# First FFN: down-projections as seven-product blocks, sums of weights by two DMAs and one addition

### Which function is being tuned?

```python
x = x + attn(cond(x))            # cond: 512x512 and gated LoRA; attn: see below
x = x + ffn(cond2(x))            # cond2: 512x512 and LoRA per sequence; ffn: SwiGLU of 1376 with LoRA

def attn(h):                     # the part that the change touches is ffn_out
    approx_out = ...             # seven 128 -> 512 products
    ffn_out = silu(h @ ffn_gate_w.T) * (h @ ffn_up_w.T) @ ffn_down_w.T     # 512 -> 1248 -> 512
    return approx_out + ffn_out
```

### Which lines change?

The first eight down-chunks are made in four blocks of seven products (`("d", k)`, two after chunk 3, two after chunk 7), whose moving operands are the eight chunks of the gated product g and sums of them. VectorE makes the sums (`g_sum`, `g_sum4`), ScalarE and VectorE split them (`g_hi1`, `g_lo1`), and VectorE adds each block's four results to X (`x_out`). The last two chunks stay plain (`tail`). The four sums of weights of a block are now made by one plain DMA, one accumulating DMA and one addition on VectorE (`sums1`). At the end of the FFN the splits of the LoRA weights come ahead of `x1(0)`, that of the fourth S2 piece behind it. Blocks number 14 instead of 10, the pieces and their slots follow, PSUM banks are dealt out anew, G has 14 places instead of 12 (DW is now two of them), and the LoRA B weights are loaded later. The second FFN's code is the same, with the index of the FFN dropped from its helpers; its outputs use other banks.

```diff
+BLOCKS = [("u", 0), ("u", 1), ("u", 2), ("u", 3), ("d", 0), ("d", 1), ("u", 4), ("u", 5), ("u", 6), ("u", 7),
+          ("d", 2), ("d", 3), ("u", 8), ("u", 9)]
+TAIL = 8
...
+P_BLOCK = []
+for _q in range(len(BLOCKS)):
+    P_BLOCK.append(len(SLOT))
+    SLOT += [0, 1] if _q % 2 == 0 else [3, 2]
+P_TAIL = len(SLOT)
+P_S13 = P_TAIL + 2
+P_S2 = P_S13 + 1
+P_W2 = P_S2 + 4
+SLOT += [0, 1, 2, 3, 0, 1, 2, 3, 0, 1, 2]
...
-        DOWNB = ((4, 5, 6, 7), (0, 1, 2, 3))
+        DOWNB = ((2, 3, 6, 7), (4, 5, 0, 1))
...
-        BASE2 = ((5, 6, 7, 0), (2, 3, 4, 5))
+        BASE2 = ((3, 6, 7, 4), (0, 1, 2, 3))
...
+            def sums_by_dma(q):
+
+                k, n, at = q % 2, q // 2 + 1, SUM_AT[q % 2]
                 pool.wait_ge(sum_in[k], 16 * n)
-                pool.dma_start(raw_flat[:, at:at + 768], parts[c][:, 1024:1792], accum_op=ALU.add).then_inc(sum_two[k], 16)
-                pool.wait_ge(sum_two[k], 16 * n)
-                pool.dma_start(raw_flat[:, at + 512:at + 1024].rearrange("p (a n) -> p a n", a=2),
-                               raw_flat[:, at + 256:at + 512].unsqueeze(1).to_broadcast([P, 2, 256]),
-                               accum_op=ALU.add).then_inc(sums_in, 16)
...
+                pool.dma_start(raw_flat[:, at:at + 768], parts[q][:, 1024:1792], accum_op=ALU.add).then_inc(sum_two[k], 16)
...
+            def enter_down(q):
+
+                copy_ab1(q, *b_free(q - 2))
+                part1_hi1(q + 1, p4_done, q)
+                g_first(q)
+                copy_e1(q)
+                g_later(q, 2)
+                copy_ab1(q + 1, *b_free(q - 1))
+                copy_bc1(q, *c_free(q - 1))
+                part2_hi1(q + 1)
+                g_later(q, 3)
...
-            x1_hi(0)
-
             act.wait_ge(lora_a_in, 16 * BATCH)
             for h in range(HALVES):
                 copy(a2_part(h, 0), a2_raw(h)).then_inc(hi_lora, 1)
+            x1_hi(0)
...
+            def sums1(q):
+                a = SUM_AT[q % 2]
+                two = raw_flat[:, a + 512:a + 1024].rearrange("p (a n) -> p a n", a=2)
+                three = raw_flat[:, a + 256:a + 512].unsqueeze(1).to_broadcast([P, 2, 256])
+                dve.wait_ge(sum_two[q % 2], 16 * (q // 2 + 1))
+                V.tensor_tensor(two, two, three, ALU.add).then_inc(sums_in, 1)
...
+            def g_sum(c):
+
+                if c % 2 == 0:
+                    dve.wait_ge(g_mul[0], c + 1)
+                    dve.wait_ge(g_mul[1], c + 1)
+                    V.tensor_tensor(T[:, 6, :], T[:, 2, :], T[:, 7, :], ALU.subtract).then_inc(g_summed, 1)
+                else:
+                    dve.wait_ge(g_mul[1], c + 1)
+                    dve.wait_ge(g_ready, event(c, 0) + 1)
+                    V.scalar_tensor_tensor(T[:, 6, :], T[:, 6, :], -1.0, T[:, 3, :], ALU.mult, ALU.subtract)
+                    V.tensor_tensor(T[:, 7, :], T[:, 3, :], T[:, 7, :], ALU.subtract).then_inc(g_summed, 1)
+
+            def g_sum4(c):
+                dve.wait_ge(g_ready, event(c, 2) + 1)
+                V.scalar_tensor_tensor(T[:, 2, :], T[:, 6, :], -1.0, T[:, 2, :], ALU.mult, ALU.subtract).then_inc(g_summed, 1)
...
+            def block1(q):
+                up = is_up(q - 1)
+                c = number(q - 1) if up else None
+                pair = up and c < TAIL and c % 2
+                if first_down(q):
+                    g_sum(c)
+                    mul0_1(c)
+                    sums1(q + 1)
+                    part1_lo1(q + 1)
+                    g_lo1(c, 1)
+                    g_lo1(c, 2)
+                    g_sum4(c)
+                    add_b1(q)
+                    g_lo1(c, 3)
+                else:
+                    if not up:
+                        x_out(q - 1, "c")
+                    else:
+                        mul0_1(c)
+                        if c < TAIL:
+                            g_sum(c)
+                    sums1(q + 1)
+                    part1_lo1(q + 1)
+                    if up and c >= TAIL:
+                        g_lo1(c, 0)
+                        g_lo1(c, 1)
+                    elif up:
+                        g_lo1(c, c % 2)
+                    add_b1(q)
+                    if pair:
+                        g_lo1(c, 2)
+                        g_sum4(c)
+                if not is_up(q):
+                    x_out(q, "a")
+                add_d1(q)
+                if pair and not first_down(q):
+                    g_lo1(c, 3)
+                part2_lo1(q + 1)
+                if is_up(q):
+                    mul1_1(number(q))
+                else:
+                    x_out(q, "d")
+                    x_out(q, "b")
...
-            for k in range(4):
+            def s2_lo(k):
                 dve.wait_ge(hi_w, P_S2 + k + 1)
                 rows, cols = LO_A if k < 3 else LO_B, slice(k * D, (k + 1) * D)
                 V.tensor_tensor(S2[rows, cols], raw_slot(P_S2 + k)[rows], f32(S2[rows, cols]), ALU.subtract).then_inc(w_ready, 1)
+
+            for k in range(3):
+                s2_lo(k)
...
-            x1(0)
             for h in range(HALVES):
                 dve.wait_ge(hi_lora, h + 1)
                 lo(a2_part(h, 1), a2_raw(h), a2_part(h, 0)).then_inc(lora_ready, 1)
+            x1(0)
+            s2_lo(3)
             for k in range(KC):
                 w_lo(P_W2 + k, W2[k])
             x1(1)
...
+            def block1(q):
+                p6_1(q)
+                p5_1(q, copied_e, q)
+                p2_1(q)
+                p7_1(q)
+                if q < LAST and not first_down(q + 1):
+                    p1_1(q + 1, *a_free(q - 1))
+                p3_1(q)
+                p4_1(q)
+
+            def enter_down(q):
+
+                p1_1(q, *a_free(q - 2))
+                p5_1(q, copied_e, q)
+                p1_1(q + 1, *a_free(q - 1))
+                p6_1(q)
+                p2_1(q)
+                p7_1(q)
+                p3_1(q)
+                p4_1(q)
+
+            def tail(h, j):
+                c = TAIL + j
+                pe.wait_ge(w_ready, P_TAIL + j + 1)
+                pe.wait_ge(g_ready, event(c, h) + 1)
+                for o in range(KC):
+                    mm = product(PB[DOWNB[h][o]], tail_w(j), tail_g(c, h), chunk(o), j == 0, c == C1 - 1)
+                    if c == C1 - 1:
+                        mm.then_inc(down1_done, 1)
...
-            for c in range(6, 9):
-                fast_chunk(0, c, nothing, next_free=(silu[0], unit(0, c - 1) + 1))
-            fast_chunk(0, 9, nothing)
+            for q in range(1, LAST + 1):
+                (enter_down if first_down(q) else block1)(q)
             for h in range(HALVES):
-                for j in range(5):
-                    down(0, h, j, down1_done)
+                for j in range(C1 - TAIL):
+                    tail(h, j)
```

More of the change, by code:

```diff
@@ L333, in build, with par @@
         MERGE_HALF, MERGE_FULL = 6, 17
[L335 to L351, removed]
+        def par(c):
+            return place(c)[1] % 2
@@ L361, in full_w, with g_of, is_up, number @@
-        def full_w(s, j):
-            return DW[:, j] if j < 2 else wu_at(2 * PLANE * (1 - s) + 2 * N * (j - 2))
+        def g_of(c, h):
+            return G[:, 2 * place(c)[1] + h]
+        def full_w(j):
+            return DW[:, j] if j < 2 else wu_at(2 * N * (j - 2))
+        def is_up(q):
+            return BLOCKS[q][0] == "u"
+        def number(q):
+            return BLOCKS[q][1]
+        def first_down(q):
+            return q <= LAST and not is_up(q) and is_up(q - 1)
+        def a_free(q):
+            return (silu[0], number(q) + 1) if is_up(q) else (out_a, number(q) + 1)
@@ new lines, in copy_ab1, with copy_bc1, copy_e1 @@
+            def copy_ab1(q, free, n):
+                act.wait_ge(free, n)
+                act.wait_ge(p1_done, q + 1)
+                copy(PB[BANK_B[0][q % 2]], PB[BANK_A[0][q % 2]]).then_inc(copied_ab, 1)
+            def copy_bc1(q, free, n):
+                act.wait_ge(free, n)
+                act.wait_ge(p6_done, q + 1)
+                copy(PB[BANK_C[0]], PB[BANK_B[0][q % 2]]).then_inc(copied_bc, 1)
+            def copy_e1(q):
+                if q:
+                    act.wait_ge(added_d, q)
+                act.wait_ge(p5_done, q + 1)
+                copy(T[:, 4, :], PB[BANK_E[0]]).then_inc(copied_e, 1)
@@ new lines, in silu1, with g_hi1 @@
+            def silu1(q, h):
+                if is_up(q):
+                    c = number(q)
+                    act.wait_ge((p2_done, p3_done)[h], q + 1)
+                    if c:
+                        act.wait_ge(g_mul[h], c)
+                    nc.scalar.activation(T[:, h, :], PB[(BANK_A, BANK_B)[h][0][q % 2]], ACT.Silu).then_inc(silu[h], 1)
+            def g_hi1(c, e=0):
+                if c >= TAIL:
+                    act.wait_ge(g_mul[e], c + 1)
+                    hi = copy(tail_g(c, e)[:, 0, :], T[:, 2 + e, :])
+                elif e == 0:
+                    act.wait_ge(g_summed, 3 * (c // 2) + 1)
```

(145 more changed lines are left out.)

871 lines of the change are left out of this document (446 added, 425 removed).

### What does the profiler show before the change?

How to read it: one execution, slowest core, us unless ns; L and a number is a source line. 1 busy time by engine, 2 the same in 40 slices (tenths; PEclk the granted TensorE clock), 3 DMA queues, 4 the chain that set the end, 5 groups by cost and what they waited for, 6 DMA issues and landing times.

```text
span 450.3 us, 5498 instructions
## 1 busy us (share of the span) xinstructions
PE 446.6 (99%) x2033; PEld 368.8 (82%) x2033; DVE 287.5 (64%) x415; ACT 196.2 (44%) x302; POOL 38.2 (8%) x57
## 2 busy tenths in 40 slices
PE   9999999999999999999999999999999999999997
PEld 7788888888888888888888888888888888888886
DVE  5756699655655345566676246989863468897631
ACT  6364442345553124656444337465641124665300
POOL 1004210252100121210000000000000000000000
DMA  8407730138721777670531010122101132122022
GB/s 283 147 0 219 186 58 1 51 100 177 183 39 47 223 142 170 154 166 25 170 111 47 17 45 3 64 79 58 55 34 26 68 95 64 47 53 65 1 97 89
DMA packets 21866, 41.22 MB, mean 92 GB/s; under 512 B 2704, under 2 KB 5536, under 8 KB 21840
## 3 DMA queue, kind: packets, MB, share of 16 engines
q1 hardware_dynamic: 16416, 32.25, 22.5%
q0 software_dynamic: 5424, 8.63, 11.1%
HBM read 36.15 MB, written 2.10 MB: 85 GB/s over the span
## 4 chain that ended last, share of the span: by engine, by line
PE 99%; DVE 0%; issue 0%
PE PS L1316 18%; PE PS L1317 18%; PE PS L1318 18%; PE PS L1454 13%; PE PS L1455 13%; PE PS L1453 13%; PE PS L1541 1%; PE PS L1379 1%; PE PS L1330 0%; PE PS L1600 0%; PE PS L1611 0%; PE PS L1610 0%; PE PS L1554 0%; PE PS L1328 0%; PE PS L1598 0%; PE PS L1562 0%
## 5 line engine op out<-in xcount | busy, mean ns | idle before, releaser
L1454 PE MATMUL PS<-HT,WU 128*128 128x512 f32 x266 | 103.6, 389 | 0.0
L1453 PE MATMUL PS<-HT,WU 128*128 128x512 f32 x266 | 103.6, 389 | 0.0
L1455 PE MATMUL PS<-HT,WU 128*128 128x512 f32 x266 | 103.5, 389 | 0.0
L1455 PEld LDWEIGHTS PS<-HT,WU 128*128 128x128 f32 x266 | 49.9, 188 | 10.4
L1453 PEld LDWEIGHTS PS<-HT,WU 128*128 128x128 f32 x266 | 50.0, 188 | 10.3
L1454 PEld LDWEIGHTS PS<-HT,WU 128*128 128x128 f32 x266 | 50.0, 188 | 10.2
L431 ACT ACTIVATE WU<-raw 128x256 fp32r<-128x256 f32 (+2 forms) x48 | 42.0, 883 | 33.4 <-DMA raw<-raw 12.4
L811 DVE TENSOR_TENSOR WU<-raw,WU 128x256 fp32r<-128x256 f32 (+2 forms) x49 | 48.5, 996 | 12.0 <-ACT WU L431 11.6
L811 DVE TENSOR_TENSOR G<-T,G 128x1024 fp32r<-128x1024 f32 (+1 forms) x33 | 33.7, 1030 | 27.8 <-ACT G L431 27.3
L431 ACT ACTIVATE PS<-PS 128x512 f32<-128x512 f32 x38 | 22.1, 583 | 58.9 <-PE PS L1455 58.1
L1316 PE MATMUL PS<-G,DW 128*128 128x512 f32 (+1 forms) x122 | 47.1, 386 | 0.0
(11 more groups left out here) (175 smaller groups left out, 687.8 us busy)
## 6 DMA issues: line engine op xcount, KB each, us to landing
raw<-in_pieces SPq DMA_DIRECT2D x87, 256.0 KB, 2.9
raw<-in_parts SPq DMA_DIRECT2D x10, 512.0 KB, 4.1
raw<-in_parts POOLq DMA_DIRECT2D x10, 384.0 KB, 5.6
raw<-raw POOLq DMA_DIRECT2D x10, 256.0 KB, 4.8
X<-in_x SPq DMA_DIRECT2D x8, 256.0 KB, 5.4
out_x<-X SPq DMA_DIRECT2D x7, 256.0 KB, 2.1
su_raw<-in_stk_up POOLq DMA_DIRECT2D x6, 192.0 KB, 2.6
T<-in_lora_b POOLq DMA_DIRECT2D x16, 32.0 KB, 2.1
```

The lines of the kernel that those rows point to most:

```text
L1453: pe.matmul(bank, w[:, 1, cols], xx[:, 0, :], start=start and kc == 0, stop=False, skip_group_check=not start)
L1454: pe.matmul(bank, w[:, 0, cols], xx[:, 1, :], start=False, stop=False, skip_group_check=not start)
L1455: mm = pe.matmul(bank, w[:, 0, cols], xx[:, 0, :], start=False, stop=kc == 1, skip_group_check=not start)
```

### How long did it take before?

| | us |
|---|---|
| median of 3 runs (lowest, highest) | 452.35 (451.96, 453.01) |
| the profiled execution's own time | 452.02 |
| its span in the trace | 450.3 |
| PE busy | 446.6 (99%) |
| DVE busy | 287.5 (64%) |
| ACT busy | 196.2 (44%) |
| the ten accumulating DMAs from HBM, median of one to landing | 5.6 |
| the ten accumulating DMAs within SBUF, median of one to landing | 4.8 |

### What was predicted before the run?

TensorE, busy all the time in the first FFN, was taken to set the pace. 452.35 - 5.4 (saving) + 4.5 (hand-over) + 3 (entries) + 0.5 (blocks after odd chunks) gave about 455, stated as 454.2 us, range 449.8 to 456.6.

### Faster or slower?

Slower: a run takes 0.91% more time than it did.

| | before | changed |
|---|---|---|
| median on the same chip, 7 runs each, us (lowest, highest) | 453.3 (451.96, 454.26) | 457.57 (456.04, 458.29) |
| ratio to before, 95% interval | | 1.0091 [1.0068, 1.0113] |
| span of the profiled execution, us | 450.3 | 455.9 |
| first FFN: its first matmul to the first one of the low-rank product behind it, us | 149.60 (660 matmuls) | 149.78 (636 matmuls) |
| hand-over: from there to the first LoRA product added to the new base, us | 12.74 | 18.26 |

The change is slower by 0.9%. Of the seven executions of the changed kernel four show a mean clock of 0.996 and three 1.000; the profiled one is of the four.

What follows compares the result with a forecast made beforehand.

Steps and rivals of the forecast that it cites:

- The waits inside the first FFN: First FFN: new TensorE waits, 3 us at two entries into down-blocks and 0.5 us for blocks after odd chunks.
- The saving: Down-chunks of the first FFN: 192 matmuls become 168, so 24 fewer take 5.4 us off the path.
- The wait at the hand-over: End of the FFN: the fourth bank comes free at about 19 us, wanted at 14.7 us; 4 to 5 us lost.
- The entries into down-blocks: Two entries needing sums of the newest chunk before 18 matmuls are done: 1.5 us each, 3 us.
- the full blocks: Blocks after odd chunks in the first FFN: they fill VectorE, costing 0.5 us.
- The discount: Whole sum: about 455 lowered to 454.2 us, since such waits are easily counted too long.

### Why the prediction had the direction right and the size too small

The prediction said slower, 454.2 us (449.8 to 456.6), which is 1.9 us above the 452.35 us it started from. The changed kernel took 457.57 us, above that range, beside 453.3 us for the kernel before on the same chip: a ratio of 1.0091 [1.0068, 1.0113], some 4.1 us of loss. About 1 us of the distance to the forecast is the kernel before, which was slower in this comparison than in its first three executions; the loss itself is over twice the one forecast.

**The main cause.** The 24 matmuls saved (5.4 us) were used up inside the first FFN by new waits: it took 149.78 us after 149.60 us. The net loss is the hand-over to the next layer (from the first low-rank product behind the first FFN to the first LoRA product added to the new base), which grew from 12.74 to 18.26 us. There a ring slot is held by a piece of weights (the fourth S2 piece) that VectorE splits only behind the new residual. The piece that comes next into that slot, the last one of W2, lands late, and behind its split stands the addition that frees a PSUM bank. TensorE stood 2.2 us there, and in the profiled execution its clock fell to the lower level for the matmuls that followed. With that one split moved ahead of the residual, the kernel measured 1.0040 [1.0027, 1.0053], its hand-over took 13.71 us, and its trace was 3.8 us shorter.

**Which step failed.** Three terms of the sum. The waits inside the first FFN were put at 3.5 us and measured 5.6 us; two of the three waits of an entered block stood in no term. The clock was put at nothing and took 1.6 us more in the profiled execution. And 0.8 us was taken off the sum without a number behind it.

**The saving: right.** 24 matmuls at 0.227 us. With its waits taken off, the first FFN would be 144.2 us.

**The wait at the hand-over: the path was right, its time partly luck.** The prediction followed the chain (slot, LoRA splits, residual, split, reload, last piece of W2, freed bank) to about 19 us after the last block of seven products; TensorE resumed at 250.04 us, 18.9 us after that block's end near 231.1. But it took the first reload of the slot as 4.1 us, and its other steps, by the times in its rows, come to about 17 us without the last reload (an estimate), which leaves some 2 us for that one. Measured were 2.8 us (from the end of the split of S13, the piece that lay in the slot before, at 234.74 to the copy at 237.50) and 3.3 us (244.74 to 248.03): two errors that cancel. Nor were the 4 to 5 us lost at the fourth bank alone. By the starts of the matmuls 2.4 us were lost there and 1.5 us ahead of it, most of that at the first piece of W2, whose split stands behind the same late one: 3.9 us. The clock was left out altogether: between 250.61 and 254.25 us matmuls started 0.40 us apart on average, nine times, not 0.227, which is 1.6 us. That makes the 5.5 us by which the hand-over grew.

**Why the clock fell.** The trace shows a granted clock of 0.50 from 252 to 254 us, the lower of the two levels (1.2 against 2.4 GHz), after TensorE had stood 2.2 us and, in the six microseconds ahead of that, 0.8 and 0.2 us. That it does not fall without these waits is shown by the executions: with the split moved ahead, which takes this wait and the one of 0.8 us away, all 16 executions of two kernels (one with the split moved alone, one with the entries reordered too) show a mean clock of 1.000, while 7 of the 15 executions of the three kernels that have both (the changed one, the one with sums on one column, the one with the third DMA) show 0.996. With TensorE given zeros to multiply during the same wait the clock stayed at 1.00 in four of four executions, and in the trace the hand-over was 1.54 us shorter, with the bank freed as late as before; that is in line with it, but four are few. In executions of the changed kernel the clock fell in four of seven, and those were about 1.7 us longer (middle spans 456.3 and 454.5 us). The Trainium skill, page "TensorE: Matmul & The Clock Gate", section "HAM oscillation — how this bites in real kernels", describes this pattern: a wait for data between stretches of matmuls lets the clock gate throttle, and the next stretch starts at the lower rate. The runs here agree, with 0.50 in the window behind the wait; they add that the same wait need not do it every time.

**The entries into down-blocks and the full blocks: the cause was half right, the sizes too small.** Forecast were 3 us for two entries, at each of which TensorE would wait for sums of the newest chunk of g, and 0.5 us for the blocks after odd chunks. By the starts of the matmuls an entered block lost about 1.8 us and a block after an odd chunk 0.6 us, twice each; with small pauses the first FFN lost 5.6 us (149.78 - 144.2). Of the 1.8 us only 0.8 stood at the entry itself, and the profile puts them down to a piece of the next block's weights, whose split stood behind those sums, a product and the addition for the sums of weights in VectorE's list; the sums' own operand was ready as its turn came. The other 1.0 us came eight to nine microseconds later and was not forecast: 0.7 us for the addition of d, which stood behind an addition to X, and 0.3 us for the larger part of the next block's weights. With the sums of g made on one column of 512, the rest left out, the waits after odd chunks vanished and the first FFN came to 148.6 us: these were VectorE's time. The entered blocks lost as much as before. With the next block's weights copied first and d added ahead of X, beside the early split, the first FFN took 148.9 us and the kernel measured 1.0001 [0.9991, 1.0011]. So with two changes of order the net loss was gone, and the saving still went into waits.

**The discount was wrong.** The terms added up to 455 us; 0.8 us was taken off because such waits are "easily counted too long". The trace shows the opposite: instead of 8 us the waits took 9.5 us, and 11.1 us with the slower clock.

**What was not the cause.** Making the last step of the sums of weights with an addition on VectorE, 0.6 us in each of 14 blocks, does not explain the loss: with the third DMA put back the kernel measured 1.0135 [1.0110, 1.0160], no faster, and its first FFN took 150.00 us. What the addition costs by itself is not shown, because ScalarE then waited 3.3 us in the first FFN for those sums, where it had waited for none. Nor is the late split slow in itself: in the kernel before, where each half of the tail has 60 matmuls (13.6 us) instead of 24 (5.4 us), it measured 0.9995 [0.9984, 1.0006]. It takes both, the shorter cover and the late split.

**What stays open.** Which part of the remaining 4.7 us of waits in the first FFN could go without more VectorE time was not tried. Nor is it known why the executions of the kernel with the third DMA spread over 3 us, beyond the lower clock (0.996) that two of the four show.

### What carries over to other kernels?

When a change shortens the dense work of the bottleneck engine, list what the other engines did behind it, and follow every ring slot and bank to the product that needs it: an order that was free under 60 matmuls cost about 2.3 us under 24, by the ratios with and without it. Count a wait of TensorE by the starts of its matmuls, not by the idle column, and add the slower clock that may follow a longer one (here after 2.2 us). An algorithm with fewer products moves work to the engines that make its sums; add up their time per block first, and the chain at its first block by itself.

### What did the runs show of the hardware?

- After a pause of TensorE of 2.2 us, and shorter ones of 0.8 and 0.2 us ahead of it, the matmuls from 250.61 to 254.25 us of the profiled execution ran at little more than half the rate, at a granted clock of 0.50; four of seven executions show the lower mean clock.
- With zeros multiplied through such a wait the mean clock was 1.000 in all four executions; without them, 7 of 15 executions that have the wait show 0.996, and none of 16 in which an earlier split took it away.
- In the changed kernel, after each pause of 0.3 us or more, the second matmul started 0.33 to 0.34 us after the first instead of 0.227 us.
